# A four-layer graph network: third layer's features on ScalarE, checks spread, a new order at two seams

## The diff under test

ScalarE makes the rectified and the scaled features of the third layer's tiles, with a negated mean from GpSimd, and VectorE keeps the low part alone. Checks 3 and 4 go from the first group of the second layer to the next, and so on; four leave that layer for the third, where ten checks stand one behind each pair. The low feature parts 12 to 17 of the second layer go between the steps of the last node scales. In the fourth layer the node's own part (`omt_scaled`) is scaled and added up ahead of the wait for the sums.

```diff
@@ -572,6 +572,7 @@
         mv = sb("mv", [P, 2, 2])
         cst = sb("cst", [P, 2])
         gv = sb("gv", [P, 2])
+        down = sb("down", [P, 2])
         gm = sb("gm", [P, 1])
         stl = sb("stl", [P, 2, 6])
 
@@ -723,8 +724,9 @@
         LN1 = [(0, TILES - 4), (TILES - 4, TILES - 2), (TILES - 2, TILES)]
         EPILOGUE_AT = {3: (13, 20)}
         WEIGH_AT = (3, 4, 6, 8)
-        CHECK_AT = [range(4 * g + 1, 4 * g + 5) for g in range(GROUPS - 2)] + [range(0), range(4 * GROUPS - 7, CHECKS1)]
-        CHECK_LOADS = [range(4 * g + 2, 4 * g + 6) for g in range(GROUPS - 2)] + [range(4 * GROUPS - 6, 4 * GROUPS - 5), range(4 * GROUPS - 5, CHECKS1)]
+        CHECK_AT = (range(1, 3), range(3, 7), range(7, 11), range(11, 15), range(15, 19), range(0), range(0))
+        CHECK_LOADS = (range(2, 4), range(4, 8), range(8, 12), range(12, 16), range(16, 19), range(19, 20), range(0))
+        CHECKS2 = 19
         TURN_AT = {False: (7, 10, 13, 16), True: (12, 16, 20, 23)}
         SIGN_AT = {False: (9, 12, 15, 18), True: (14, 18, 22, 25)}
         LATE_AT = ({12: (0, 0), 20: (0, 1), 25: (1, 0)}, {3: (1, 1), 13: (2, 0), 20: (2, 1)})
@@ -859,8 +861,6 @@
                     sp.dma_start(slots3[q % 4].rearrange("p j c -> p (j c)").bitcast(U8), a8_dram[q, :, :])\
                       .then_inc(slot_here[q % 4], 16)
 
-                load_check(12, 1, CHECKS1)
-                load_check(13, 0, CHECKS1 + 1)
                 for q in range(1, PAIRS):
                     wait(mm_done[2], 2 * q + 2)
                     if q == 1:
@@ -872,9 +872,9 @@
                         load_pair(2, q + 2, q % 2)
                     else:
                         load_slot(q - PAIRS + 4)
-                    if q == 8:
-                        load_check(13, 1, CHECKS1 + 2)
-                        load_check(14, 0, CHECKS1 + 3)
+                    n = CHECKS2 + q
+                    if n < CHECKS1 + 4:
+                        load_check(n // 2, n % 2, n)
 
                 wait(mm_done[3], 2)
                 load_slot(4)
@@ -952,6 +952,7 @@
                         g.wait_ge(aggd, t + 1)
                         g.sem_inc(waited, 1)
                         g.tensor_scalar(gv[:, p:p + 1], mv[:, p, 1:2], EPS, None, ALU.add).then_inc(gs, 1)
+                        g.tensor_scalar(down[:, p:p + 1], mv[:, p, 0:1], -1.0, None, ALU.mult).then_inc(rstdd, 1)
                         g.wait_ge(gs, 2 * t + 1)
                         g.sem_inc(waited, 1)
                         g.tensor_tensor(gv[:, p:p + 1], gv[:, p:p + 1], minus_half[:, 0, 0:1], ALU.pow).then_inc(gs, 1)
@@ -1167,10 +1168,20 @@
                     for t in range(4 * g, min(4 * g + 4, TILES)):
                         sign_product(t)
 
+                for t in range(TILES):
+                    p = t % 2
+                    a.wait_ge(rstdd, 2 * t + 2)
+                    if t >= 2:
+                        a.wait_ge(x_ready[3], t - 1)
+                    a.activation(ubuf[:, p, :], xs[:, t, :], ACT.Relu, bias=down[:, p:p + 1]).then_inc(nrm, 1)
+                    a.wait_ge(nrm, 2 * t + 1)
+                    a.activation(x_layer[3][:, t, 0:F], ubuf[:, p, :], ACT.Copy, scale=cst[:, p:p + 1]).then_inc(nrm, 1)
+
                 def product(t, p, s):
-                    a.wait_ge(mm_done[3], t + 1)
-                    a.activation(tb[:, p * F:(p + 1) * F], quarter[2 * s + p][:, F:2 * F], ACT.Copy,
-                                 scale=t_scaled[:]).then_inc(tl_done[3], 1)
+                    if not (isinstance(t, int) and t < 2):
+                        a.wait_ge(z_done[3], t - 1)
+                    a.activation(tb[:, p * F:(p + 1) * F], x_layer[3][:, bass.ds(t, 1), F:2 * F].rearrange("p a f -> p (a f)"),
+                                 ACT.Copy, scale=omt_scaled[:]).then_inc(tl_done[3], 1)
 
                 def turned_copy(t):
                     a.wait_ge(zt_psum[3], t + 1)
@@ -1541,13 +1552,17 @@
                     step(v.tensor_tensor(mean[:, lo:hi], stats[:, lo:hi, 1], stats[:, lo:hi, 4], ALU.add))
                     step(v.tensor_scalar(neg_mean[:, lo:hi], mean[:, lo:hi], -0.5, None, ALU.mult))
 
-                def variances(step, lo, hi, scaled=False):
+                def variances(step, lo, hi, scaled=False, between=()):
 
                     far, var = apart[:, lo:hi], base[:, 1, lo:hi]
                     step(v.tensor_tensor(far, stats[:, lo:hi, 1], stats[:, lo:hi, 4], ALU.subtract))
                     step(v.scalar_tensor_tensor(far, far, 0.25, far, ALU.mult, ALU.mult))
+                    for j in between[:1]:
+                        low1(j, j + 1)
                     step(v.tensor_tensor(var, stats[:, lo:hi, 2], stats[:, lo:hi, 5], ALU.add))
                     step(v.scalar_tensor_tensor(var, var, 1.0 / F, far, ALU.mult, ALU.add))
+                    for j in between[1:]:
+                        low1(j, j + 1)
                     if scaled:
                         v.tensor_scalar(var, var, SCALE ** -2, EPS * SCALE ** -2, ALU.mult, ALU.add).then_inc(ln, 1)
                     else:
@@ -1713,7 +1728,7 @@
 
                 ln_step = chain(lnv, 0)
 
-                def row_sizes(run):
+                def row_sizes(run, between=()):
 
                     lo, hi = LN1[run]
                     v.wait_ge(xc, 2 * hi)
@@ -1722,7 +1737,9 @@
                     means(ln_step, lo, hi)
                     ln_step(v.tensor_scalar(base[:, 0, lo:hi], rowsum[:, lo:hi], 1.0, None, ALU.max))
                     ln_step(v.tensor_scalar(has_one[:, lo:hi], rowsum[:, lo:hi], 0.0, 1.0 / SCALE, ALU.is_gt, ALU.mult))
-                    variances(ln_step, lo, hi)
+                    for j in between[:1]:
+                        low1(j, j + 1)
+                    variances(ln_step, lo, hi, between=between[1:])
 
                 def row_scales(run):
 
@@ -1795,10 +1812,11 @@
                 low1(8, 12)
                 for p in range(2):
                     elu(t + 2 + p, p)
-                row_sizes(2)
-                low1(12, 16)
+                low1(12, 13)
+                row_sizes(2, (13, 14, 15))
+                low1(16, 18)
                 row_scales(2)
-                low1(16, TILES)
+                low1(18, TILES)
                 v.wait_ge(late_w, 64)
                 v.wait_ge(w1_done, 1)
                 v.scalar_tensor_tensor(w1_16[:, 1], w_sb[1], WT, w1_16[:, 0], ALU.mult, ALU.subtract).then_inc(w1_done, 1)
@@ -1830,17 +1848,17 @@
 
                 for layer in L:
                     def product(t, p, s):
-                        v.wait_ge(mm_done[layer], t + 1)
                         y, z, tl = quarter[2 * s + p][:, 0:F], y_sb[:, p, 0:F], tb[:, p * F:(p + 1) * F]
                         v.wait_ge(tl_done[layer], t + 1)
                         if layer == 3:
                             hi = x_layer[3][:, bass.ds(t, 1), 0:F].rearrange("p a f -> p (a f)")
-                            lo = x_layer[3][:, bass.ds(t, 1), F:2 * F].rearrange("p a f -> p (a f)")
-                            v.scalar_tensor_tensor(z, y, t_scaled[:], tl, ALU.mult, ALU.add).then_inc(zc[3], 1)
+                            y_low = quarter[2 * s + p][:, F:2 * F]
+                            v.scalar_tensor_tensor(tl, hi, omt_scaled[:], tl, ALU.mult, ALU.add).then_inc(zc[3], 1)
+                            v.wait_ge(mm_done[3], t + 1)
                             v.wait_ge(zc[3], 2 * t + 1)
-                            v.scalar_tensor_tensor(z, hi, omt_scaled[:], z, ALU.mult, ALU.add).then_inc(zc[3], 1)
+                            v.scalar_tensor_tensor(z, y_low, t_scaled[:], tl, ALU.mult, ALU.add).then_inc(zc[3], 1)
                             v.wait_ge(zc[3], 2 * t + 2)
-                            v.scalar_tensor_tensor(z, lo, omt_scaled[:], z, ALU.mult, ALU.add).then_inc(z_done[3], 1)
+                            v.scalar_tensor_tensor(z, y, t_scaled[:], z, ALU.mult, ALU.add).then_inc(z_done[3], 1)
 
                     def update(t, p, k, first=False, r=0):
                         xt = xs[:, bass.ds(t, 1), :].rearrange("p a f -> p (a f)")
@@ -1884,12 +1902,6 @@
 
                     def norm(t, p):
 
-                        v.wait_ge(rstdd, t + 1)
-                        v.tensor_scalar(ubuf[:, p:p + 1, :], xs[:, bass.ds(t, 1), :], mv[:, p, 0:1], 0.0,
-                                        ALU.subtract, ALU.max).then_inc(nrm, 1)
-                        v.wait_ge(nrm, 2 * t + 1)
-                        v.tensor_scalar(x_layer[3][:, bass.ds(t, 1), 0:F], ubuf[:, p:p + 1, :], cst[:, p:p + 1], None,
-                                        ALU.mult).then_inc(nrm, 1)
                         v.wait_ge(nrm, 2 * t + 2)
                         v.scalar_tensor_tensor(x_layer[3][:, bass.ds(t, 1), F:2 * F], ubuf[:, p:p + 1, :], cst[:, p:p + 1],
                                                x_layer[3][:, bass.ds(t, 1), 0:F], ALU.mult, ALU.subtract)\
@@ -1967,17 +1979,10 @@
                                 check(n, n % 2)
```

(15 more changed lines are left out.)

## The computation

```python
h = jnp.maximum(_layernorm(x), 0.0)
x = x + _L0(h)     # graph attention, softmax over e and -e, then elu
h = jnp.maximum(_layernorm(x), 0.0)
x = x + relu((d_inv_sqrt[:, None] * adj * d_inv_sqrt[None, :]) @ h @ W + b)
h = jnp.maximum(_layernorm(x), 0.0)
x = x + relu(adj @ (maximum(sign(h), 0) @ sign(weight).T))
h = jnp.maximum(_layernorm(x), 0.0)
x = x + (1.0 - t) * (h @ weight) + t * (adj @ (h @ weight))
```

## Where the time went without the edit

| what | before |
|---|---|
| device time, median (range) | 993.16 us (993.0 to 995.17) |
| the profiled execution: time, span | 995.02 us, 993.4 us |
| TensorE busy | 941.2 us (95%) |
| VectorE, ScalarE, GpSimd busy | 770.4, 516.5, 92.8 us |
| mean granted TensorE clock | 0.978 of full speed |
| one check, VectorE L1828 | 1883 ns, 52 times |
| update of a third-layer tile: L1865, L1868, L1871 | 419, 427, 182 ns |
| features of a tile: L1888, L1891, L1894 | 338, 353, 485 ns |
| fourth layer's sum of a tile: L1839, L1841, L1843 | 484, 485, 485 ns |
| ScalarE, 128x256 with a per-node scale (L1122, L1127) | 0.49 us each |
| third layer's products (L1464), a tile of 26 | 2.9 us |

### One profiled run, no edit

How to read it: one execution, slowest core, us unless ns; L and a number is a source line. 1 busy time by engine, 2 the same in 40 slices (tenths; PEclk the granted TensorE clock), 3 DMA queues, 4 the chain that set the end, 5 groups by cost and what they waited for, 6 DMA issues and landing times.

```text
span 993.4 us, 19079 instructions
## 1 busy us (share of the span) xinstructions
PE 941.2 (95%) x7105; PEld 689.5 (69%) x7105; DVE 770.4 (78%) x1164; ACT 516.5 (52%) x882; POOL 92.8 (9%) x180
## 2 busy tenths in 40 slices
PE   8889999999999999999999998999979979999995
PEld 8457788888888888888887444555668855555552
DVE  7688899999999999999997786566457774666664
ACT  6476799888888889888887611111110001111110
POOL 4100010101001001010021000000004330000000
PEclk9889999999999999999999998999989999999998
DMA  4905175474666647547333235555555535666642
GB/s 173 125 11 75 10 104 81 46 100 74 57 85 86 65 66 100 82 43 108 42 55 144 111 126 206 197 188 186 188 177 203 206 104 181 211 212 211 210 151 63
DMA packets 39882, 120.79 MB, mean 122 GB/s; under 512 B 4604, under 2 KB 24597, under 8 KB 39701
## 3 DMA queue, kind: packets, MB, share of 16 engines
q1 hardware_dynamic: 27653, 97.94, 28.0%
q0 software_dynamic: 10944, 21.30, 23.4%
q10 hardware_dynamic: 1232, 0.85, 0.3%
HBM read 169.48 MB, written 14.50 MB: 185 GB/s over the span
## 4 chain that ended last, share of the span: by engine, by line
PE 44%; DVE 34%; issue 10%; ACT 7%; DVEq 1%; DMA 1%; POOL 0%; ACTq 0%; POOLq 0%
PE f_ya L1476 14%; PE f_ya L1414 12%; DVE f_wm L1660 9%; DVE f_gb L1661 7%; PE f_ya L1464 6%; DVE f_s_mat L1666 6%; ACT f_gb L1025 4%; DVE f_s_mat L1671 2%; PE f_ya L1250 2%; PE f_yb L1357 2%; PE f_yb L1385 2%; ACT f_s_mat L1035 2%; PE f_yb L1250 1%; PE f_yb L1299 1%; PE f_ya L1299 1%
## 5 line engine op out<-in xcount | busy, mean ns | idle before, releaser
L1299 PE MATMUL f_ya<-f_x_mat,f_s_mat 128*128 128x257 f16 x2028 | 334.5, 273 | 11.7 <-DVE f_s_mat L1671 6.9
L1299 PE MATMUL f_yb<-f_x_mat,f_s_mat 128*128 128x257 f16 x2028 | 333.2, 273 | 0.0
L1299 PEld LDWEIGHTS f_ya<-f_x_mat,f_s_mat 128*128 128x128 f16 x2028 | 193.3, 98 | 41.7 <-issue 17.5
L1299 PEld LDWEIGHTS f_yb<-f_x_mat,f_s_mat 128*128 128x128 f16 x2028 | 198.2, 98 | 24.9
L1025 ACT ACTIVATE f_gb<-f_e_tile,f_expc 128x256 f32<-128x256 f32 x338 | 139.7, 493 | 0.0
L1828 DVE SCALAR_TENSOR_TENSOR f_gb<-f_gb 128x1664 f32<-128x1664 f32 x52 | 97.5, 1886 | 26.5 <-DMA f_gb<-adj_dram 26.5
L1660 DVE TENSOR_TENSOR f_wm<-f_gb,f_a 128x1792 f32<-128x1792 f32 (+1 forms) x52 | 98.2, 1888 | 16.3 <-ACT f_gb L1025 14.5
L1035 ACT ACTIVATE f_s_mat<-f_wm 128x1792 f16<-128x1792 f32 (+1 forms) x52 | 82.7, 1590 | 49.4 <-DVE f_wm L1660 49.2
L1666 DVE SCALAR_TENSOR_TENSOR f_s_mat<-f_wm,f_s_mat 128x1792 f16<-128x1792 f32 (+1 forms) x52 | 98.4, 1892 | 6.0 <-ACT f_s_mat L1035 2.2
L1671 DVE SCALAR_TENSOR_TENSOR f_s_mat<-f_gb,f_s_mat 128x1792 f16<-128x1792 f32 (+1 forms) x52 | 98.0, 1885 | 0.2 <-issue 0.2
L1661 DVE SCALAR_TENSOR_TENSOR f_gb<-f_gb,f_a 128x1792 f32<-128x1792 f32 (+1 forms) x52 | 98.1, 1887 | 0.0
(11 more groups left out here) (184 smaller groups left out, 929.8 us busy)
## 6 DMA issues: line engine op xcount, KB each, us to landing
f_gb<-adj_dram SPq DMA_DIRECT2D x52, 832.0 KB, 5.5
f_a<-f_a_dram SPq DMA_DIRECT2D x23, 832.0 KB, 4.6
f_wm<-f_a_dram SPq DMA_DIRECT2D x16, 832.0 KB, 4.5
f_rows<-adj_dram POOLq DMA_DIRECT2D x24, 416.0 KB, 7.2
f_a<-adj_t_dram POOLq DMA_DIRECT2D x26, 224.0 KB, 9.9
f_a_dram<-f_a SPq DMA_DIRECT2D x26, 224.0 KB, 3.6
f_a<-adj_t_dram POOLq DMA_DIRECT2D x26, 192.0 KB, 8.3
f_a_dram<-f_a SPq DMA_DIRECT2D x26, 192.0 KB, 4.6
```

Of the source, the lines that this page charges most:

```text
L1299: return pe.matmul(bank[:, 0:F + 1], s_mat[:, j, side, i], x_mat[:, j, x_side, 0:F + 1], start=start, stop=stop)
```

## On the chip

Faster: a run takes 1.5% less time than it did.

| | before | after |
|---|---|---|
| device time, median | 993.08 us (991.26 to 995.17, 4 runs) | 977.97 us (977.5 to 980.87, 4 runs) |
| ratio, 95% interval | | 0.9853 (0.9826 to 0.988) |
| the profiled execution: time, span | 995.02 us, 993.4 us | 980.87 us, 978.9 us |
| TensorE busy | 941.2 us | 937.8 us |
| VectorE, ScalarE, GpSimd busy | 770.4, 516.5, 92.8 us | 749.2, 541.0, 94.1 us |

The kernel became 15.1 us faster, beyond the range forecast (978.5 to 988.5 us, likeliest 984.3). Six points that both traces have show where. Each row is the time from the point above it to its own; the forecast column holds the terms of the prediction. The two profiled executions took 1.9 and 2.9 us more than the medians of their kernels, so the rows show where time lies and not the median's gain to the tenth.

What follows compares the result with a forecast made beforehand. TensorE, 95% busy, was taken as the bound, with VectorE bounding the third layer. The terms summed as 993.2 - 1.5 - 4.0 - 2.3 - 1.1 = 984.3 us, range 978.5 to 988.5.

Steps and rivals of the forecast that it cites:

- The two waits in the second layer: TensorE's waits between the node scales and ahead of the first projection: minus about 1.5 us and minus 4.0 us.
- The third layer's earlier start: Without four checks at the second layer's end, the third layer starts about 6.2 us earlier, near 735 us.
- The loss inside the third layer: Of the 6.2 us won at the third layer's start, 2.3 stay, so 3.9 us are lost inside it.
- ten pairs at 6.5 us: Third layer: a pair takes 1.1 to its aggregate, 3.1 of chain, 0.4 and 1.85 for its check, above TensorE's 5.84.
- The chain from aggregate over GpSimd and two ScalarE passes: Third layer: 1.8 us to GpSimd's last step, some 0.25 for negated mean, two ScalarE passes of 0.49 with handover: 3.1.
- The rival that a check would hold GpSimd's small step: Third layer: odd tile's features about 1.05 us late in each of ten pairs, 994.8 us; chance of slower overall 0.04.
- 977 us, for a chain shorter by 0.6 us: Better case: with that shorter chain, TensorE would pace the third layer and 977 us were possible; no separate chance given.
- VectorE bounds the third layer before the change: Before the change, 26 VectorE tiles of 2.7 us and four checks last until the last feature at 817.4 to 817.9.
- The fourth layer, forecast unchanged: In the fourth layer TensorE remains the bound; change forecast up to its last group of products: 0.
- The tail, forecast at 1.1 us: Fourth layer's end: the last tile's ScalarE pass of 0.48 and one VectorE pass of 0.50 leave: minus 1.1 us.

## Afterwards

### Why the forecast missed: waits were charged their length alone

The kernel gained 15.1 us where 8.8 were forecast. The places were named rightly: TensorE's waits at the seams between the layers, and VectorE in the third layer. The step that failed is the price of TensorE's two waits in the second layer: they were charged their length, and nothing for the slower clock behind them. By the two traces, whose spans differ by 14.5 us where the forecast's terms make 8.9, that is 3.2 us of the 5.6 missed. The third layer lost 2.1 us less than forecast, its start and the tail gave 0.5 each, the fourth layer took 1.1 back, and 0.4 came ahead of the second layer's products.

**The two waits in the second layer, forecast at 1.5 and 4.0 us, gave 3.1 and 5.6.** This is the main cause of the extra gain. Before the change TensorE stood 2.3 us for the node scales and 4.0 us for the low sums; its granted clock then read 0.50 of full speed (1.2 in place of 2.4 GHz) from 554 to 556 us and from 600 to 604 us, which the forecast left out. After the change the first wait is 0.7 us and the second is gone, a new one of 0.9 us stands behind the first group, and the clock reads 1.00 throughout; so the waits themselves gave 1.6 and 3.1 us, and the clock the rest, 1.5 and 2.5. With TensorE given throwaway products in these two waits of the kernel before, the clock stayed at 1.00, and the work behind them took 1.7 and 2.4 us less though the waits ended within 0.2 us of when they had; that kernel was 2.2 us faster (0.8 to 3.5), as its first gain was lost again in the second wait. With four checks of the kernel after put back behind the second layer's first group, a wait of 4.8 us came back and the stretch from the first group's sums to the last took 6.6 us more, 1.8 us above the wait. The Trainium skill, page "TensorE: Matmul & The Clock Gate", section "Part 1: The HAM clock gate (the "warmup" mystery)", says that the array's clock is halved when it has idled and released by sustained work, and that the stretch at half speed differs from run to run; by that rule the traces agree (0.50 and 1.00 are the two levels). They agree on the variation too: behind the same wait of 2.3 us the clock was 0.50 from 554 us in the kernel before, and 1.00 in the kernel before with its loop written out.

So what such a wait costs differs between executions: 1.5 and 2.5 us are what these two traces show, each of one execution, and not a fixed price.

**The third layer's earlier start, forecast at 6.2 us, came to 6.7.** Four checks with late loads had held the update that frees TensorE's first bank; without them it comes as soon as the sums are there. With four checks put there again, TensorE stood 6.6 us and the update came 19.1 us after the last sums, in place of 12.4.

**The loss inside the third layer, forecast at 3.9 us, was 1.8.** The terms were a little too large: ten pairs at 6.5 us took 6.33 each, and the rest of the layer 15.0 us in place of 15.7. The chain from aggregate over GpSimd and two ScalarE passes was put at 3.1 us and measured 2.96, so VectorE stands 1.18 us a pair. The rival that a check would hold GpSimd's small step did not happen: in each of ten pairs that step began about 0.2 us ahead of the check, took 0.34 us and not 1.92, and was through in time. The forecast also named 977 us, for a chain shorter by 0.6 us with TensorE pacing the layer. That the measured 977.97 lies near it is chance: the chain was shorter by 0.14 us, and VectorE still paced the layer.

**What the forecast did not see is which part of the change serves the third layer.** That did not make the total wrong, since the pair after the change was priced nearly right; it makes the reason wrong. Parts changed or put back alone (the last row holds two at once) measured:

| kernel | time, us | against | by medians, us | by ratios, us |
|---|---|---|---|---|
| before, with VectorE's loop over pairs written out only | 987.78 | before, 993.38 | -5.6 | -5.8 |
| after, features back on VectorE | 981.81 | after, 977.97 | +3.8 | +2.0 |
| after, four of ten checks back at the second layer's end | 979.37 | after | +1.4 | -0.9 |
| after, four checks behind the first group | 984.59 | after | +6.6 | +4.5 |
| after, node scales and the fourth layer's sum as before | 982.45 | after | +4.5 | +3.3 |

The last column compares each kernel's ratio to the kernel before with that of the kernel after (0.9853). It is uncertain by about 3.3 us in the four lower rows (both intervals combined), so the second and the third row of the table are within the noise, and what those parts do is read from their traces.

The loop cost VectorE 0.3 us a tile: two dependent steps of the features stood 0.52 us apart in it and 0.36 outside. Written out, VectorE keeps up with TensorE and the layer falls from 76.5 to 71.5 us, 5.0 of the 5.6 us that this edit gave. The move of features to ScalarE, told as the change's first item, is worth only 0.25 us a pair beside that (with the features back on VectorE a pair took 6.58 us in place of 6.33), since VectorE spends most of what it is spared on waiting for the chain. And the spreading of four checks over the layer wins 6.7 us ahead of it and loses 7.0 us in it (78.3 against 71.3 us with six checks), because the check makes VectorE the slower engine again. The 71.3 us even hold a stretch at half clock, 0.50 from 732 to 736 us behind the wait of 6.6 us, where the kernel after reads 1.00. So the forecast's statement that VectorE bounds the third layer before the change is true, but it took that layer's 2.7 us a tile as the price of the steps and not of the loop.

**The fourth layer, forecast unchanged, lost 1.1 us, which is no more than its clock varies.** TensorE's last wait ahead of it is 2.5 us long (1.99 before), and the clock read 0.50 from 802 to 806 us, longer than before the change (0.62 and 0.53 from 816 to 820). But the kernel after with four checks put back behind the first group had the same wait of 2.5 us there and took 161.9 us from the last features to the last group of products, as the kernel before did, against 163.0. And the kernel before with the two earlier waits filled had the same 1.99 us as before, kept its clock at 1.00 behind them and took 160.2 us.

**The tail, forecast at 1.1 us, gave 1.6.** One ScalarE pass of 0.48 and one VectorE pass of 0.50 left it as forecast: the wait behind the last products fell from 2.21 to 1.24 us. The last six products then took 0.82 us in place of 1.44, at the upper clock level. That too varies: with the wait at 2.21 us they took 1.27 us in the kernel after with scales and sum as before, and 0.86 in the kernel before with only the loop written out. The node's own part of the last tile doesn't come quite early enough: it stands behind the last check. With that order and the node scales undone together, the tail went back to 6.4 us from 5.0.

### What to carry to other kernels

Price a wait of the engine that bounds the kernel by its length and by the clock behind it, as a range: here waits of 2.3 us cost 2.3 to 4.0, one of 4.0 us 6.4 and one of 4.8 us 6.6, and waits of under 1 us had no slower clock behind them. Before a step is moved to another engine, compare the same step inside and outside a loop: where a diff also writes a loop out, that may be the larger part. When filler work is moved out of one seam into a layer, first set both engines' time per tile side by side there; as long as the layer's pace has no slack, the move only shifts the loss.

### What the runs showed of the hardware that was not expected

- A wait of TensorE of 2.3 us was followed by the lower clock level in some kernels and not in others with the same code around it (0.50 at 554 us; 1.00 with another kernel's wait of the same length). Waits of 0.5 to 0.9 us, four of them in the third layer, were not followed by it.
- In a loop, dependent 128x256 steps of VectorE started 0.16 us later behind one another than the same steps written out (0.52 against 0.36 us), where the tile's address comes from the loop's register.
- A small GpSimd step that began 0.05 us behind the start of a check on VectorE took 1.92 us once in the kernel before, until the check had ended. In the kernel after, where it began about 0.2 us ahead of the check, it took 0.34 us each time, and as much where no check followed.
